# Residual of the last attention on VectorE, its affine folded into the weights, and a new order of the last norms and experts

**Profiler page.** One profiled execution on the slowest core, in us unless ns is written; L12 is line 12 of the kernel. 1 busy time (PEld: TensorE's weight loads), 2 busy tenths in 40 slices (PEclk: granted clock), 3 DMA queues, 4 the chain that ended last, 5 costly groups with the idle time before them and its releaser, 6 DMA issues.

```text
span 1426.3 us, 26246 instructions
## 1 busy us (share of the span) xinstructions
PE 1163.8 (82%) x9789; PEld 741.6 (52%) x9789; DVE 810.9 (57%) x1763; ACT 643.1 (45%) x1370; POOL 552.9 (39%) x1126
## 2 busy tenths in 40 slices
PE   4599999999999999999999963603287865785688
PEld 3355666656666666666666642201265654653443
DVE  3445555655566566565666522225798989835432
ACT  0326555555554555555455421301546546443444
POOL 3201445734545545455454443178512224212100
PEclk9769999999999999999999986955676777677889
DMA  3100000000000000000000011112000000000000
GB/s 81 20 1 2 2 2 2 5 5 2 4 2 2 2 2 2 2 2 2 2 3 2 2 30 60 62 16 21 7 1 1 1 1 1 12 1 6 11 11 17
DMA packets 31290, 14.59 MB, mean 10 GB/s; under 512 B 27570, under 2 KB 28562, under 8 KB 31165
## 3 DMA queue, kind: packets, MB, share of 16 engines
q1 hardware_dynamic: 26557, 11.01, 3.2%
q0 software_dynamic: 4608, 1.91, 1.5%
HBM read 6.52 MB, written 7.27 MB: 10 GB/s over the span
## 4 chain that ended last, share of the span: by engine, by line
PE 74%; DVE 15%; issue 4%; POOL 2%; ACT 2%; DMA 2%; SPq 0%; DVEq 0%; POOLq 0%; ACTq 0%
PE psum L753 20%; PE psum L734 10%; PE psum L662 8%; PE psum L725 7%; PE psum L709 3%; PE psum L1001 3%; PE psum L647 2%; PE psum L981 2%; PE psum L572 1%; DVE arena L1971 1%; PE psum L991 1%; PE psum L1016 1%; PE psum L667 1%; PE psum L850 1%; PE psum L804 1%
## 5 line engine op out<-in xcount | busy, mean ns | idle before, releaser
L1436 ACT ACTIVATE arena<-psum 125x500 f32<-125x500 f32 x576 | 306.8, 585 | 338.8 <-PE psum L734 338.8
L1777 DVE TENSOR_REDUCE arena<-psum 125x1 f32<-125x500 f32 x384 | 242.6, 673 | 203.1 <-PE psum L662 202.9
L662 PE MATMUL psum<-arena 32*125 32x500 f32 (+1 forms) x1536 | 324.5, 520 | 0.6 <-ACT arena L1427 0.6
L753 PE MATMUL psum<-arena,XN 125*64 125x250 f32 x2304 | 307.9, 388 | 0.2 <-ACT arena L1436 0.2
L734 PE MATMUL psum<-arena 32*125 32x250 f32 x2304 | 291.7, 370 | 0.0
L734 PEld LDWEIGHTS psum<-arena 32*125 32x125 f32 x2304 | 214.6, 183 | 11.8 <-issue 1.0
L753 PEld LDWEIGHTS psum<-arena,XN 125*64 125x64 f32 x2304 | 140.3, 136 | 121.2 <-issue 78.6
L1780 DVE TENSOR_REDUCE arena<-psum 125x2 f32<-125x500 f32 x192 | 121.4, 674 | 71.9 <-PE psum L662 71.9
L1193 POOL TENSOR_TENSOR lnst<-lnst,mhalf 125x12 f32<-125x12 f32 x14 | 32.2, 2297 | 256.9 <-DVE lnst L1756 256.9
L662 PEld LDWEIGHTS psum<-arena 32*125 32x125 f32 x1536 | 128.1, 184 | 4.1 <-issue 2.4
L725 PE MATMUL psum<-arena,onesb 3*125 3x500 bf16 x576 | 122.4, 422 | 1.4 <-DMA arena<-arena 1.4
(11 more groups left out here) (337 smaller groups left out, 1951.3 us busy)
## 6 DMA issues: line engine op xcount, KB each, us to landing
arena<-arena SPq DMA_DIRECT2D x192, 1.5 KB
expert_in<-XN SPq DMA_DIRECT2D x8, 256.0 KB, 4.8
arena<-expert_in SPq DMA_DIRECT2D x4, 512.0 KB, 5.1
expert_out<-arena SPq DMA_DIRECT2D x4, 512.0 KB, 2.6
out<-H SPq DMA_DIRECT2D x16, 93.8 KB
expert_in<-XN,slot_in POOLq DMA_INDIRECT x48, 2.5
XN<-expert_out,slot_out POOLq DMA_INDIRECT x48, 3.9
arena<-in_L_ffn_w SPq DMA_DIRECT2D x2, 256.0 KB
```

Of the source, the lines that this page charges most:

```text
L662: last = pe.matmul(ps[0:R, at_:at_ + hi - lo], QH[row:row + 32, b, g, j * R:(j + 1) * R], KH[row:row + 32, b, g, lo:hi], start=True, stop= ...
L753: last = pe.matmul(ctx_bank[64 * h2:64 * h2 + 64, 0:THIRD], XN[:, p, c, a, :], PR[:, x % 4, h2, i * THIRD:(i + 1) * THIRD], start=(c == 0) ...
L1436: act.activation(PR[:, x % 4, h2, :], st_bank[(2 * x + h2) % 3][0:R, 0:2 * THIRD], ACT.Exp)\
L1777: dve.reduce_max(MX[:, q % 2, 0, 2 * h2 + tile:2 * h2 + tile + 1], ps[0:R, 0:2 * THIRD], AX)\
```

**Old kernel.**

| what | value |
|---|---|
| time, three runs | 1428.61 us median (1426.0 to 1433.91) |
| profiled execution | 1428.26 us, span 1426.3 us |
| busy over the span | PE 82%, DVE 57%, ACT 45%, POOL 39% |
| granted clock of TensorE, mean | 0.874 |
| chain that ended last | PE 74%, DVE 15%, issue 4%, POOL 2%, ACT 2% |
| second layer, 930 to 1427 us (497 us), busy | PE 318.1, DVE 316.3, ACT 210.9, POOL 147.8 us |
| first indirect gather starts on POOL | 920.95 us |
| first chunk of quarter 0 starts on DVE (L1971) | 1025.45 us |
| one indirect gather on POOL | 1.27 us, every 1.57 us |
| residual on POOL, quarter 2 | L1310 2.72 us, L1311 2.41 us |
| `ln_g` and `ln_b` on POOL, quarter 0 | L1342 2.46 us, L1343 1.87 us |
| last six expert steps, first L981 to last L1016 | 1389.17 to 1420.70 us |

**Computes.**

```python
h = conv stack(x)
h = h + L0_attn(layernorm(h))           # 8 heads, softmax
h = h + L0_ffn(layernorm(h))            # 8 experts, top 1, capacity, nan_to_num
h = h + L1_attn(layernorm(h))
h = h + L1_ffn(layernorm(h))            # 6 experts, top 2

def L1_attn(x, ...):
    ...                                  # hop MLP, tanh/sin/cos phases, running sums over time
    combined = mh_out + kv_ret
    mu, var = combined.mean(-1), combined.var(-1)
    lnx = (combined - mu) / sqrt(var + 1e-05) * ln_g + ln_b
    return x + (lnx @ out_w + out_b)     # x is the normed input

def L1_ffn(features, ...):
    rh = relu(features @ router_w1 + router_b1)
    p = softmax(rh @ router_w2 + router_b2)
    top_w, top_i = top_k(p, 2); w = softmax(top_w)
    h1 = relu(features @ w1[e] + b1[e]); h2 = relu(h1 @ w2[e] + b2[e]); y = h2 @ w3[e] + b3[e]
    return sum of w * y over the two chosen experts
```

**Change tried.**

- The residual and the output bias are added to `h` by VectorE right behind the running mean of the same quarter, and no longer by GpSimd.
- `ln_g` is multiplied into the rows of `out_w` once, ahead of the second layer, and `ln_b @ out_w` is added to `out_b` once; GpSimd's two passes per quarter are gone, and the transposes of norm 2 wait for its scaling alone.
- The first quarter's transposes and running mean stand ahead of the second quarter's gathered rows; the position reciprocal is formed at the head of the list, and GpSimd's positions ahead of the wait for the first experts. Four tiles of the second quarter are gathered ahead of the first scaling, where it was three; likewise the second scaling stands ahead of all of quarter 3's gathers.
- Norms 2 and 3 of a quarter stand in events next to each other (the last `transpose` 8 events of x behind the first `centre`, where it was 11), the router's work is spread over four events (`weighed` is new), and expert steps go one per x from x = 23 on, where it was up to two per x. A step waits, as ahead of the change, for its quarter's `gates`, which come at x = 22, 26, 32 and 38 (22, 28 and 34 inside the loop ahead of the change, the last behind it).

Core of the diff (new constants and columns, loads of `ln_g` and `ln_b` as columns, and semaphore names are left out):

```diff
--- before.py
+++ after.py
@@ -325,46 +325,18 @@
 
 
 
-        ROOM, EARLY, PER = 16, True, 2
         steps1 = [(p, th, ep) for p in range(NP) for th in range(2) for ep in range(3)]
-        head1 = [(kind, p) for p in range(NP) for kind in ("router", "logit", "gates")]
-        body1 = [("step", k) for k in range(len(steps1) + 3)]
-        given = []
-
-        def ffn_events(x):
-
-            heads = 0
-            while head1 and heads < (1 if x is not None else 2):
-                kind, p = head1[0]
-                if x is not None and x <= NJ * (p + 1) + 13:
-                    break
-                events.append(head1.pop(0))
-                given.append((kind, p, x))
-                heads += 1
-            done = 0
-            while body1 and (x is None or done < PER):
-                k = body1[0][1]
-                p = steps1[min(k, len(steps1) - 1)][0]
-                now = [g for g in given if g[0:2] == ("gates", p)]
-                if x is not None and (not now or now[0][2] == x):
-                    break
-                if x is None and not now:
-                    while ("gates", p) in head1:
-                        kind, n = head1[0]
-                        events.append(head1.pop(0))
-                        given.append((kind, n, None))
-                events.append(body1.pop(0))
-                done += 1
-                if x is None and head1 and k % 2 == 1:
-                    kind, n = head1[0]
-                    events.append(head1.pop(0))
-                    given.append((kind, n, None))
-
-        events = [("gathered", 0), ("centre", 1, 0), ("variance", 1, 0), ("gathered", 1), ("centre", 1, 1),
-                  ("transpose", 1, 0), ("mean", 0), ("variance", 1, 1), ("hidden", 0), ("tokens", 0, 0),
-                  ("tokens", 0, 1), ("transpose", 1, 1), ("widths", 0), ("sines", 0), ("mean", 1), ("weights", 0),
+        ROOM, FIRST, PER = 16, 23, 1
+        norm_at = {0: (8, 9, 10, 11, 12, 13, 14, 16), 1: (14, 15, 16, 17, 18, 19, 20, 22),
+                   2: (20, 21, 22, 23, 24, 25, 26, 28), 3: (26, 27, 28, 29, 30, 31, 32, 34)}
+        gate_at = {0: 19, 1: 23, 2: 29, 3: 35}
+        todo = [("step", k) for k in range(len(steps1) + 3)]
+
+        events = [("places", 0), ("gathered", 0), ("centre", 1, 0), ("variance", 1, 0), ("transpose", 1, 0), ("mean", 0),
+                  ("gathered", 1), ("hidden", 0), ("centre", 1, 1), ("variance", 1, 1), ("tokens", 0, 0), ("tokens", 0, 1),
+                  ("transpose", 1, 1), ("widths", 0), ("sines", 0), ("mean", 1), ("weights", 0),
                   ("cosines", 0), ("chunk", 0)]
-        for x in range(NT + 14):
+        for x in range(NT + 16):
             p, k = divmod(x, NJ)
             if x < NT:
                 events.append(("features", x))
@@ -382,15 +354,20 @@
                 events.append([("gathered", p + 2), ("centre", 1, p + 2), ("variance", 1, p + 2),
                                ("normalize", 1, p + 2), ("transpose", 1, p + 2), ("mean", p + 2)][k])
             for p in range(NP):
-                k = x - NJ * (p + 1) - 2
-                if 0 <= k <= 11 and k not in (3, 9, 10):
-                    events.append((("centre", "variance", "normalize", "", "transpose", "product",
-                                    "centre", "variance", "normalize", "", "", "transpose")[k], 2 + k // 6, p))
+                for n, name in enumerate((("centre", 2), ("variance", 2), ("normalize", 2), ("transpose", 2),
+                                          ("product", 0), ("centre", 3), ("variance", 3), ("transpose", 3))):
+                    if norm_at[p][n] == x:
+                        events.append((*name, p))
+            for p in range(NP):
+                if 0 <= x - gate_at[p] <= 3:
+                    events.append((("router", "logit", "weighed", "gates")[x - gate_at[p]], p))
             if x == ROOM:
                 events.append(("room", 0))
-            if EARLY:
-                ffn_events(x)
-        ffn_events(None)
+            for _ in range(PER if x >= FIRST else 0):
+                k = todo[0][1]
+                if x > gate_at[steps1[min(k, len(steps1) - 1)][0]] + 3:
+                    events.append(todo.pop(0))
+        events += todo
 
         ffn_order = [("h1", 0), ("h1", 1), ("y", 0), ("h1", 2), ("y", 1), ("yb", 0), ("h1", 3), ("y", 2), ("yb", 1),
                      ("y", 3), ("yb", 2), ("yb", 3)]
...
@@ -926,6 +904,7 @@
 
             def product(p):
 
+                pe.wait_ge(S["out_scaled"], 1)
                 for h in range(2):
                     emptied(pe, ("xt", 2, p, h))
                 for h in range(2):
@@ -1025,10 +1004,13 @@
                     last = pe.transpose(ps[0:R, m * 128:(m + 1) * 128], YS[:, n % 2, m * R:(m + 1) * R], ident)
                 last.then_inc(done, 1)
 
+            pe.wait_ge(S["shift_rows"], 1)
+            ps, done = take(pe, "out_bias")
+            pe.matmul(ps[0:R, 0:128], QF[:, 0, 0:R], W["outw"], start=True, stop=True).then_inc(done, 1)
             for event in events:
                 kind, x = event[0:2]
                 if kind == "transpose":
-                    transposes(x, xn_tile, event[2], S["lnx"] if x == 2 else S[f"normed{x}"])
+                    transposes(x, xn_tile, event[2], S[f"normed{x}"])
                 elif kind == "hidden":
                     hidden(x)
                 elif kind == "tokens":
...
@@ -1304,30 +1284,20 @@
                             bounds_check=E0 * ROWS - 1, oob_is_err=False).then_inc(gathered[p], 16)
 
 
-            def residual(p):
-
-                pool.wait_ge(S["normed1"], p + 1)
-                link(pool.tensor_tensor(pairs(H, p), pairs(H, p), pairs(XN, p), ALU.add))
-                pool.tensor_tensor(pairs(H, p), pairs(H, p), rows(bias[0:R, OB:OB + D], 2 * NJ), ALU.add)\
-                    .then_inc(S["h_pre"], 1)
-
-            gather(0)
-
             pool.iota(out=pos1, pattern=[[1, L]], base=1, channel_multiplier=0,
                       allow_small_or_imprecise_dtypes=True).then_inc(S["pos"], 1)
-            gather(1, range(3))
+            pool.wait_ge(S["y_stored"], 16 * 4)
+            gather(0)
+            gather(1, range(4))
             scale(1, 0)
-            gather(1, range(3, NJ))
+            gather(1, range(4, NJ))
             gather(2)
-            gather(3, range(3))
             scale(1, 1)
-            gather(3, range(3, NJ))
+            gather(3)
 
             for event in events:
                 kind, x = event[0:2]
-                if kind == "mean":
-                    residual(x)
-                elif kind == "weights":
+                if kind == "weights":
 
                     g = slice(2 * NJ * x, 2 * NJ * (x + 1))
                     pool.wait_ge(S["gc"], x + 1)
@@ -1335,13 +1305,6 @@
                     pool.tensor_scalar(GA[:, 5, g], GA[:, 5, g], RS, None, ALU.mult).then_inc(S["rg"], 1)
                 elif kind == "variance" and not (x == 1 and event[2] < 2):
                     scale(x, event[2])
-                elif kind == "normalize" and x == 2:
-
-                    p = event[2]
-                    pool.wait_ge(S["normed2"], p + 1)
-                    link(pool.tensor_tensor(pairs(XN, p), pairs(XN, p), rows(bias[0:R, LNG:LNG + D], 12), ALU.mult))
-                    pool.tensor_tensor(pairs(XN, p), pairs(XN, p), rows(bias[0:R, LNB:LNB + D], 12), ALU.add)\
-                        .then_inc(S["lnx"], 1)
                 elif kind == "room":
 
                     k = jobs[("ao", NT - 1)]
@@ -1591,10 +1554,13 @@
                 act.wait_ge(S["route1"], 3 * p + 2)
                 act.activation(g1[:, 3, :], g1[:, 2, :], ACT.Exp).then_inc(S["route1_ex"], 1)
 
-            def gate_tiles(p):
+            def last_softmax(p):
 
                 act.wait_ge(S["route1"], 3 * p + 3)
                 act.activation(g1[:, 5, :], g1[:, 4, :], ACT.Exp).then_inc(S["route1_ex"], 1)
+
+            def gate_tiles(p):
+
                 if p == 0:
                     i = jobs[("ret", 3 * NJ - 1)]
                     act.wait_ge(full[i % 8], i // 8 + 1)
@@ -1634,6 +1600,11 @@
                     act.activation(H2R[(2 * k + a) % 4], ps[:, 0:HALF], ACT.Relu, bias=W["e2b"][:, ep:ep + 1])\
                        .then_inc(done, 1)
 
+            act.wait_ge(S["dma_weights"], 16 * len(wd))
+            act.activation(QF[:, 0, 0:R], ones[:, 0:R], ACT.Copy, scale=W["lnb"]).then_inc(S["shift_rows"], 1)
+            k = jobs["out_bias"]
+            act.wait_ge(full[k % 8], k // 8 + 1)
+            act.activation(W["outw"], W["outw"], ACT.Copy, scale=W["lng"]).then_inc(S["out_scaled"], 1)
             for event in events:
                 kind, x = event[0:2]
                 if kind == "centre":
...
@@ -1882,6 +1855,13 @@
                 link(dve.tensor_tensor(pairs(H, p), pairs(H, p), y, ALU.add))
 
 
+            def residual(p):
+
+                dve.wait_ge(S["normed1"], p + 1)
```

(37 more changed lines are left out.)

**Forecast.** The second layer was taken as bound by PE waiting in the head, nearly always busy DVE in the loop, and PE idling between steps in the tail; 19 + 7 + 22 = 48 us saved gives 1381 us, range 1362 to 1404.

**After the run.** Faster: a run takes 4.5% less time than it did.

| | before | after |
|---|---|---|
| time, median of four runs | 1427.81 us (1426.0 to 1433.91) | 1363.20 us (1362.18 to 1372.07) |
| ratio | | 0.9547, 95% interval 0.9502 to 0.9593 |
| profiled execution | 1428.26 us, span 1426.3 us | 1372.07 us, span 1370.2 us |

The change makes the kernel 64.6 us faster. The profiled execution of the changed kernel is its longest; the other three took 1362.2 to 1363.7 us. So stages are compared by length, not by clock time.

A forecast was written before the change was run, and what follows sets the result against it.

The forecast's parts named there:

- The forecast's case for a slower kernel: Second layer: engines and banks couple steps to norms, tail loses 15 us net, gathers hold head; about 1440 us; slower 0.02.
- Tail, forecast 22 us: Tail: one step per x between norm and router events, and shorter norm chains, return 22 of some 40 us PE idle.
- The steps themselves, 5.2 us each, stay: Tail: the expert steps keep their length of 5.2 us each.
- The affine in the norm chains: Tail: 3 to 4 us of affine comes off each norm chain, counted within the tail's 22 us.
- Loop, forecast 7 us: Main loop: removing two residuals and two affines from GpSimd gives DVE 11 us; moved residuals cost 4; net 7 us.
- Head, forecast 19 us: Head: quarter 0's mean and hidden products fill idle time, saving 16 us; widths without GpSimd's residual beside them save 3.
- GpSimd's gathers as a cap: Head: GpSimd's 48 gathers, 1.57 us apart, end near 1005 us whatever the order and cap the head's gain there.

**Why the prediction was right.**

The forecast was 1381 us, in a range of 1362 to 1404 us, and faster with a chance of 0.94. The kernel takes 1363.2 us (ratio 0.9547, interval 0.9502 to 0.9593), only 1.2 us inside the fast edge of the range, and the interval reaches beyond it. The direction and the three places of the gain were right; their sizes were not: 19, 7 and 22 us were forecast for head, loop and tail, and 13.2, 14.6 and 35.1 us were measured between the same marks of the two traces. That the head gave less hides a part of what loop and tail gave more. The head lasts from the first gather of the first experts' rows to VectorE's first chunk, the loop from there to TensorE's first transposes of the gates, the tail from there to the end. The forecast's case for a slower kernel, a tail that loses 15 us because steps and norms hold each other up, did not come.

**The main cause is the new order of the norms, the router and the expert steps.** With that order alone put back the kernel takes 1402.7 us (ratio 0.9813): about 38 of the 65 us, by the two ratios. In the tail, from the first transposes of the gates to the end, TensorE idled 39.9 of 172.2 us before the change, 12.7 of 137.2 us after it, and 38.5 of 167.3 us with the old order back. Nearly half of it is the rhythm alone: with up to two expert steps in each round x of the event list, where the change puts one, and all else as changed the kernel takes 1381.1 us, since the six steps of a quarter run out and TensorE waits 14.8 us (4.2 us with one step) for VectorE's weights of the next quarter.

**Tail, forecast 22 us, measured 35: the mechanism was right, the term was too small.** The forecast was that steps laid between the norm and router events would give back 22 of some 40 us of idle time. They gave back 27. The rest of the miss is that TensorE's busy time in the tail was taken as fixed: it fell from 132.3 to 124.5 us. The busy time falls with the idle time, as the granted clock rises: 39.9 us idle, clock 0.85 and 132.3 us busy before; 38.5, 0.86 and 128.8 with the old order put back; 24.2, 0.91 and 126.7 with two steps per round; 12.7, 0.95 and 124.5 with the change. The clock is 1.00 in all of the windows from 1260 to 1350 us, where 0.90, 0.72 and 0.85 stood before. "The steps themselves, 5.2 us each, stay" held nearly: the matmuls of the 24 steps took 106.7 us before and 103.6 us after. More came from the router's logits and the transposes of the gates, which stood right behind TensorE's waits: 12.8 us before, 8.4 us after. The changed kernel's profiled execution has a tail of 137.2 us; in four other traces with the same order of the tail it is 133.0 to 134.0 us, so the gain may be 38 to 39 us.

**The affine in the norm chains was given a worth in the tail that it doesn't have.** The forecast counted 3 to 4 us off each chain. With GpSimd's two passes put back the tail took 134.0 us, no longer than in the other runs with the new order. Steps stand in front of the transposes and cover the passes.

**Loop, forecast 7 us, measured 14.6: the contention was sized rightly, the share of the order was left out.** The forecast was that taking two residual and two affine pairs off GpSimd gives VectorE 11 us back, and that the two moved residuals cost it 4. With the affine passes alone put back on GpSimd, VectorE was busy 5.3 us more in the loop and the loop took 4.7 us more. With the residual alone put back there, VectorE was busy 2.2 us more though it did four instructions of together 3.8 us less, so the others were slowed by 6.0 us, and the loop took 3.9 us more. Together that is 11.3 us of slowing and 8.6 us of the loop, near the 11 and the 7 of the forecast. Three of the costliest chunk instructions show it. VectorE's groups in the loop before (line, shapes, count | busy us, mean ns | idle before):

```profile
L1974 DVE TENSOR_TENSOR arena<-arena 125x512 f32<-125x512 f32 x12 | 12.0, 998 | 0.4
L1975 DVE TENSOR_TENSOR arena<-arena 125x512 f32<-125x512 f32 x12 | 10.9, 907 | 0.0
L1977 DVE TENSOR_TENSOR arena<-arena 125x512 f32<-125x512 f32 x12 | 9.8, 816 | 0.4
```

and after (the same three instructions):

```profile
L1954 DVE TENSOR_TENSOR arena<-arena 125x512 f32<-125x512 f32 x12 | 8.3, 692 | 0.4
L1957 DVE TENSOR_TENSOR arena<-arena 125x512 f32<-125x512 f32 x12 | 8.3, 692 | 0.4
L1955 DVE TENSOR_TENSOR arena<-arena 125x512 f32<-125x512 f32 x12 | 8.2, 684 | 0.0
```

The mean of each is now its undisturbed time. The Trainium skill ("SBUF — State Buffer", section "SBUF: two separate sides") says that VectorE and GpSimd share one pair of ports, which an instruction of VectorE with two SBUF inputs and one of GpSimd that reads SBUF take by turns and for their whole length. The trace agrees: 0.69 us alone and 1.92 us beside the residual for such an instruction. The other part of the loop's gain comes with the order, which the forecast had counted in the tail only: with the old order of norms, router and steps put back alone the loop took 219.5 us, 5.4 us more. Most of that stands at the loop's end, where TensorE waits for the first quarter's gates: 5.3 us with the old order, 0.7 us with the router's work one round earlier.

**Head, forecast 19 us, measured 13.2: the step that failed is that the token tiles would keep their length.** Their start came as forecast, 15.7 us earlier behind the first gather on VectorE (16 were forecast), and the residual off GpSimd, which had run beside the widths, gave 3.0 us with the new order of the head and 4.9 us with the old one (3 were forecast). But the six tiles took 18.5 us where they had taken 10.0. On TensorE they start 16.7 us earlier and take 8.5 us longer, and the stretch from their end to the first chunk is 5.0 us shorter, which gives the 13.2 us. TensorE now idles 9.82 us between the hidden products and the tiles, where it had idled 0.71 us, and does the tiles at a granted clock of 0.50 instead of 1.00. With 20 extra matmuls of 375 columns put into that gap the clock was 1.00, the tiles took 9.9 us, the head was 5.9 us shorter and the kernel took 1358.3 us. The Trainium skill ("TensorE: Matmul & The Clock Gate", section "HAM oscillation — how this bites in real kernels") says that an engine left waiting drops to half clock, so that the work behind the wait starts slow; this trace agrees, with 1.27 us against 0.70 us for the same two matmuls.

**GpSimd's gathers as a cap.** The forecast said that GpSimd's 48 gathers of the first experts' rows end near 1005 us in any order and cap the head there. They start 1.57 us apart as before, and end 88.9 us behind the first one before the change (at 1009.8 us), 87.0 us behind it after: about the same in both orders, but some 5 us later than the forecast had it. With the head's order put back alone the kernel takes 1369.8 us, the head 99.6 us and the loop 213.3 us; with the new order the head is 91.3 us and the loop 214.0 us, so 0.7 us at most was given back. With the gap filled and the head at 85.4 us the loop was 0.8 us longer, and ScalarE waited 6.2 us for GpSimd's last factor of the first quarter where it had waited 4.2. GpSimd then starts that factor right behind its last gather (at 1011.63 us, the gather ends at 1011.60), where in the changed kernel it idles 4.5 us ahead of it. So a cap there fits what was measured once the head is near 85 us long; at 91 us the gathers don't hold it.

**What stays open.** The parts put back one at a time cost, by their ratios, 38 us (order of the tail), 3 us (affine), 6 us (residual) and 6 us (order of the head), together 53 of 65 us. The rest lies in how they act together or in the intervals, which are some 5 to 6 us wide for each of these runs and 13 us for the changed kernel; it wasn't taken apart.

**What to carry to other kernels.**

When engines walk one list in order, and independent work runs out while a long dependent chain is still under way, lay the units of that work one by one between the links of the chain: here one expert step per round instead of two was worth 16 to 18 us, by one number. Count the granted clock into what filled gaps give back, and into what a new gap costs: work that is moved earlier, away from the work ahead of it, can come at half clock. Small elementwise passes on GpSimd beside a busy VectorE are not free: in the loop 19.7 us of them slowed VectorE by 11.3 us. They cost time only where VectorE bounds the stage: in the loop, and not in the tail. When an order is changed, look for the wait that ends at a stage's edge too: here 4.6 us of the loop's gain were such a wait.

**What the runs showed of the hardware.**

The level at which a stretch of matmuls is entered can stay with it. The token tiles, the same matmuls in the same order, ran at a granted clock of 1.00 throughout when they followed on other matmuls (before the change, where a window from 994 to 1005 us has 1.00, and with the gap filled), and at 0.50 throughout behind a gap of 9.82 us. In the second case TensorE was busy for 9.11 and then 10.00 of 10 us and the clock still didn't rise within these 20 us. It is not so for every stretch: the hidden products just ahead of that gap, also entered at half clock, rose to full (3.03 us for the first four matmuls of 375 columns at 966.58 us, 1.57 us for the next four at 972.04 us). What tells the two stretches apart, no run here shows.

The passes of GpSimd slowed VectorE by a little over half of the time that GpSimd spent in them: in the loop the residual put back on GpSimd kept it busy 10.3 us more and slowed VectorE's instructions by 6.0 us, and the passes of the affine put back kept it busy 9.4 us more and slowed VectorE by 5.3 us. A single instruction can be hit much harder, 1.92 us where it takes 0.69 us alone.
